# Graph attention: three PSUM banks each for spread logits and weighed sums, and the rescaling exponent as a ninth row

### What does this kernel compute?

```python
h = (x @ W).reshape(n, H, F)
a_src = jnp.sum(h * att_src[None], axis=-1)
a_dst = jnp.sum(h * att_dst[None], axis=-1)
e = jax.nn.leaky_relu(a_src[src] + a_dst[dst], 0.2)
m = jax.ops.segment_max(e, dst, num_segments=n)
ex = jnp.exp(e - m[dst])
denom = jax.ops.segment_sum(ex, dst, num_segments=n)
alpha = ex / (denom[dst] + 1e-16)
msg = h[src] * alpha[..., None]
out = jax.ops.segment_sum(msg, dst, num_segments=n)
```

### What was edited?

The weighed sums rotate over three PSUM banks instead of two, and the spread logits over three instead of four (bank 5 changes sides). The exponents of the first bucket's rescaling, which had their own small instructions on a tile `fm` and their own semaphore `s_f`, become row 8 of the tile `lg` of the group's edge logits and pass through the same instructions. The copy of the next old maximum moves behind the leaky ReLU.

```diff
-SP_BANKS = (0, 1, 4, 5)
+SP_BANKS, WT_BANKS = (0, 1, 4), (2, 3, 5)
...
-        lg = Y[:, o3:o3 + GR * 2 * H].rearrange("p (s h) -> p s h", s=GR)
+        lg = Y[:, o3:o3 + (GR + 1) * 2 * H].rearrange("p (s h) -> p s h", h=2 * H)
...
-                        act.activation(group_at(k)[:, :, D:W3], lower, ACT.Exp).then_inc(s_ex, 1)
-                        act.wait_ge(s_f, k + 1)
-                        act.activation(f_x[:, 0:H], f_e[:, 0:H], ACT.Exp).then_inc(s_fx, 1)
+                        act.activation(group_at(k)[:, :, D:W3], lower[:, 0:GR, :], ACT.Exp).then_inc(s_ex, 1)
+                        act.activation(f_x, lower[:, GR, :], ACT.Exp).then_inc(s_fx, 1)
...
-                if c > 1:
-                    pe.wait_ge(s_add3, c - 1)
-                pe.matmul(ps[:, 2 + c % 2, 0:W3], ohb[:, c % OHR, :], group_at(c // GR)[:, c % GR, 0:W3],
+                n = len(WT_BANKS)
+                if c >= n:
+                    pe.wait_ge(s_add3, c - n + 1)
+                pe.matmul(ps[:, WT_BANKS[c % n], 0:W3], ohb[:, c % OHR, :], group_at(c // GR)[:, c % GR, 0:W3],
...
-                link.begin(dve.tensor_tensor(lg[:, :, 0:H], own[:, :, 0:H], group_at(k)[:, :, D:W3], ALU.add))
-                link.begin(dve.tensor_tensor(fm[:, 0:H], old_m[:, 0:H], d_t, ALU.add))
-                link.begin(dve.tensor_tensor(fm[:, H:2 * H], m_t, d_t, ALU.add))
-                link.begin(dve.tensor_copy(lg[:, :, H:2 * H], own[:, :, H:2 * H]))
+                e0, e1 = lg[:, 0:GR, 0:H], lg[:, 0:GR, H:2 * H]
+                link.begin(dve.tensor_tensor(e0, own[:, :, 0:H], group_at(k)[:, :, D:W3], ALU.add))
+                link.begin(dve.tensor_tensor(lg[:, GR, 0:H], old_m, d_t, ALU.add))
+                link.begin(dve.tensor_tensor(lg[:, GR, H:2 * H], m_t, d_t, ALU.add))
+                link.begin(dve.tensor_copy(e1, own[:, :, H:2 * H]))
                 link.ended()
-                dve.tensor_tensor(lg[:, :, H:2 * H], lg[:, :, H:2 * H], own[:, :, 0:H], ALU.add).then_inc(s_l0, 1)
-                link.begin(dve.scalar_tensor_tensor(fm, fm, 0.2, fm, ALU.mult, ALU.max))
-                if next_t is not None:
-                    link.begin(dve.tensor_copy(old_m[:, 0:H], tile_at(max_l, next_t, H)))
+                dve.tensor_tensor(e1, e1, own[:, :, 0:H], ALU.add).then_inc(s_l0, 1)
                 dve.wait_ge(s_l0, k + 1)
                 link.begin(dve.scalar_tensor_tensor(lg, lg, 0.2, lg, ALU.mult, ALU.max))
+                if next_t is not None:
+                    link.begin(dve.tensor_copy(old_m, tile_at(max_l, next_t, H)))
                 link.ended()
-                link.begin(dve.tensor_tensor(lg[:, :, H:2 * H], lg[:, :, H:2 * H], lg[:, :, 0:H], ALU.max))
-                dve.tensor_tensor(f_e[:, 0:H], fm[:, 0:H], fm[:, H:2 * H], ALU.subtract).then_inc(s_f, 1)
-                link.ended()
+                link(dve.tensor_tensor(lg[:, :, H:2 * H], lg[:, :, H:2 * H], lg[:, :, 0:H], ALU.max))
                 dve.tensor_tensor(lower, lg[:, :, 0:H], lg[:, :, H:2 * H], ALU.subtract).then_inc(s_e, 1)
```

More of the change, by code:

```diff
@@ L279, in program @@
         o3 += GR * H
-        lg = Y[:, o3:o3 + GR * 2 * H].rearrange("p (s h) -> p s h", s=GR)
-        o3 += GR * 2 * H
-        lower = Y[:, o3:o3 + GR * H].rearrange("p (s h) -> p s h", s=GR)
-        o3 += GR * H
+        lg = Y[:, o3:o3 + (GR + 1) * 2 * H].rearrange("p (s h) -> p s h", h=2 * H)
+        o3 += (GR + 1) * 2 * H
+        lower = Y[:, o3:o3 + (GR + 1) * H].rearrange("p (s h) -> p s h", h=H)
+        o3 += (GR + 1) * H
         red = Y[:, o3:o3 + 4 * H].rearrange("p (s h) -> p s h", s=4)
         o3 += 4 * H
-        old_m, fm, f_e, f_x = (Y[:, o3 + 2 * H * k:o3 + 2 * H * (k + 1)] for k in range(4))
-        o3 += 8 * H
+        old_m, f_x = (Y[:, o3 + H * k:o3 + H * (k + 1)] for k in range(2))
+        o3 += 2 * H
         assert o3 <= NT * D
@@ L987, in _ @@
                         logit_rows(i + 1)
-            act.wait_ge(s_f, NGR + 1)
+            act.wait_ge(s_f, 1)
             act.activation(ex_l, t_l, ACT.Exp).then_inc(s_fx, 1)
@@ L1937, in added @@
                     dve.wait_ge(s_add3, c)
-                dve.tensor_tensor(tile_at(A, t, W3), tile_at(A, t, W3), ps[:, 2 + c % 2, 0:W3], ALU.add).then_inc(s_add3, 1)
+                dve.tensor_tensor(tile_at(A, t, W3), tile_at(A, t, W3), ps[:, WT_BANKS[c % len(WT_BANKS)], 0:W3], ALU.add)\
+                    .then_inc(s_add3, 1)
             def lowered(k, t, next_t):
@@ L1967, in rescaled @@
                     dve.wait_ge(s_add3, GR * k)
-                f4 = f_x[:, 0:H].rearrange("p (h o) -> p h o", o=1).broadcast_to([P, H, F])
+                f4 = f_x.rearrange("p (h o) -> p h o", o=1).broadcast_to([P, H, F])
                 link.begin(dve.tensor_tensor(a_t.rearrange("p (h f) -> p h f", f=F), a_t.rearrange("p (h f) -> p h f", f=F), f4,
@@ L1971, in rescaled @@
                 a_d = A[:, bass.ds(t, 1), D:W3].rearrange("p o h -> p (o h)")
-                link.begin(dve.tensor_tensor(a_d, a_d, f_x[:, 0:H], ALU.mult))
+                link.begin(dve.tensor_tensor(a_d, a_d, f_x, ALU.mult))
                 link.ended()
             tiles = {0: group_buckets(mybir.EngineType.DVE, 0)}
-            link(dve.tensor_copy(old_m[:, 0:H], tile_at(max_l, tiles[0][0], H)))
+            link(dve.tensor_copy(old_m, tile_at(max_l, tiles[0][0], H)))
             for i in range(NGR + 2):
```

### What does the profiler show before the change?

One profiled execution on the slowest core, in us unless ns is written; L12 is line 12 of the kernel. 1 busy time (PEld: TensorE's weight loads), 2 busy tenths in 40 slices (PEclk: granted clock), 3 DMA queues, 4 the chain that ended last, 5 costly groups with the idle time before them and its releaser, 6 DMA issues.

```text
span 8044.3 us, 101845 instructions
## 1 busy us (share of the span) xinstructions
PE 6426.8 (80%) x25150; PEld 3767.7 (47%) x25150; DVE 4884.6 (61%) x16458; ACT 2406.7 (30%) x7382; POOL 5130.1 (64%) x5401
## 2 busy tenths in 40 slices
PE   8987878879888888888887777747888868888881
PEld 5554555534444444444443333314555546666660
DVE  7876666644344444444443444455777768888888
ACT  4760111112111111011110000001222248888885
POOL 4776777710277776777776777737777756666650
PEclk9998899989899999899997676758999989999995
DMA  1003333343455555455556555544333355555561
GB/s 56 3 18 94 106 106 105 106 92 122 139 153 157 158 158 141 135 158 158 159 158 141 158 157 158 158 111 118 111 111 111 112 120 172 173 172 174 175 162 64
DMA packets 517464, 1033.06 MB, mean 128 GB/s; under 512 B 109303, under 2 KB 302620, under 8 KB 516766
## 3 DMA queue, kind: packets, MB, share of 16 engines
q0 software_dynamic: 252160, 659.72, 31.3%
q1 hardware_dynamic: 157246, 263.62, 9.1%
q10 hardware_dynamic: 107488, 103.21, 3.7%
HBM read 795.05 MB, written 231.10 MB: 128 GB/s over the span
## 4 chain that ended last, share of the span: by engine, by line
PE 48%; DMA 16%; issue 13%; DVE 11%; POOL 9%; ACT 1%; DVEq 1%; SPq 0%; ACTq 0%; POOLq 0%
PE ps L1050 18%; DMA g<-rel_d,edges 13%; POOL g L687 7%; PE ps L1261 5%; PE ps L1228 4%; PE ps L1413 3%; PE ps L1401 2%; DMA g<-rows_d,edges 2%; POOL slots_d L673 2%; PE ps L1098 2%; DVE AY L1938 2%; DVE AY L1693 2%; PE ps L1039 1%; PE ps L1100 1%; PE ps L1391 1%
## 5 line engine op out<-in xcount | busy, mean ns | idle before, releaser
L687 POOL DMA_INDIRECT g<-rel_d,edges x2496 | 2364.0, 947 | 1314.4 <-DMA rel_d<-g 489.6
L1693 DVE TENSOR_TENSOR AY<-AY,ps 128x256 f32 (+1 forms) x4160 | 1744.9, 419 | 2332.5 <-PE ps L1050 2311.1
L1050 PE MATMUL ps<-g,rows 128*128 128x256 f32 (+1 forms) x4160 | 1469.9, 460 | 612.6 <-DMA g<-rel_d,edges 217.1
L1050 PE MATMUL ps<-g,oh 128*128 128x256 f32 (+1 forms) x4160 | 1466.0, 460 | 375.2 <-issue 127.7
L1050 PEld LDWEIGHTS ps<-g,rows 128*128 128x128 f32 x4160 | 766.3, 214 | 1323.3 <-DVE oh L1676 598.7
L1050 PEld LDWEIGHTS ps<-g,oh 128*128 128x128 f32 x4160 | 788.6, 216 | 959.2 <-issue 428.8
L687 POOL DMA_INDIRECT g<-rows_d,edges x832 | 797.9, 959 | 358.9 <-issue 140.1
L687 POOL DMA_INDIRECT g<-in_x,edges x832 | 788.3, 947 | 282.7 <-PE ps L1050 165.5
L1261 PE MATMUL ps<-AY,turned 128*128 128x512 f32 x1568 | 762.4, 610 | 0.9 <-ACT turned L714 0.9
L714 ACT ACTIVATE wt<-ps 128x512 f32<-128x512 f32 (+1 forms) x450 | 251.0, 559 | 1531.8 <-PE ps L1261 1505.2
L1676 DVE TENSOR_SCALAR oh<-col,edges 128x128 f32<-128x128 f32 x2080 | 626.8, 302 | 54.0 <-issue 50.2
(11 more groups left out here) (389 smaller groups left out, 8820.7 us busy)
## 6 DMA issues: line engine op xcount, KB each, us to landing
rel_d<-wt ACTq DMA_DIRECT2D x392, 256.0 KB, 2.4
wt<-lanes_d SPq DMA_DIRECT2D x104, 512.0 KB
AY<-marks_d SPq DMA_DIRECT2D x104, 512.0 KB, 4.1
rel_d<-g SPq DMA_DIRECT2D x49, 1024.0 KB, 4.4
g<-rel_d,edges POOLq DMA_INDIRECT x2496, 2.8
marks_d<-oh SPq DMA_DIRECT2D x104, 256.0 KB, 2.3
marks_d<-rows SPq DMA_DIRECT2D x104, 256.0 KB, 2.3
g<-in_x,edges POOLq DMA_INDIRECT x832, 2.7
```

Of the source, the lines that this page charges most:

```text
L687: pool.indirect_dma_start(out=g[:, j, 0:width], out_offset=None, in_=table, in_offset=bass.IndirectOffsetOnAxis(ap=edges[:, word, c:c + 1] ...
L1050: pe.matmul(sum_slot(order, j), one_hot_at(j % OHS), g[:, j, 0:width], start=True, stop=True).then_inc(s_mm, 1)
L1693: dve.tensor_tensor(tile_at(A, t, width), tile_at(A, t, width), sum_slot(order, j), ALU.add)\
```

### How fast was the old version?

| what | value |
|---|---|
| time, median of 3 runs | 8055.72 us (8055.51 to 8056.4) |
| profiled execution, its own time | 8046.14 us |
| span of the profiled execution | 8044.3 us |
| first and last start of the sums (line 1413), us from the span's start | 6577.2 and 7868.0 |
| 7200 to 7400 us, busy of 200 us: PE, DVE, ACT, POOL | 172.35, 168.78, 166.56, 123.26 |
| granted TensorE clock, 7200 to 7400 us | 0.97 of full speed |

### What did the forecast say?

The prediction took attention, 1291 us for 104 groups, to be bound by VectorE, TensorE and ScalarE waiting on one another in a ring, none full. 8055.7 - 113 (waits) - 10 (ninth row) gave about 7930 us, between 7875 and 8005.

### Faster or slower?

The kernel now needs 1.3% less time.

| what | before | after |
|---|---|---|
| time, median of 4 runs | 8056.06 us | 7953.99 us |
| lowest and highest | 8055.51 and 8061.77 us | 7950.61 and 7959.84 us |
| ratio of the times, 95% interval | | 0.9872, 0.9855 to 0.9890 |
| span of the profiled execution | 8044.3 us | 7950.1 us |
| first to last sum in attention | 6577.3 to 7868.0, 1290.7 us | 6589.6 to 7773.7, 1184.1 us |

The kernel became 102 us faster. In the two profiled executions the pipeline of attention lost 106.6 us. What lies ahead of it came out 12 us longer, though its code is the same; across the six profiles of this study the first sum began between 6577 and 6590 us, so this is scatter.

The account below looks back on a forecast made before the run.

Parts of the forecast that it names:

- The wait that goes, and where it pays: TensorE's sums wait 1.5 us a group for additions; most goes with a third bank, paying only where VectorE waits for TensorE.
- 80% of 1.36 us: VectorE's waits for own logits (0.72 us a group) and spreads (0.64 us) were to shrink by about 1.1 us a group.
- the own logits still need the last maximum: In attention, the reason given why some of VectorE's 0.72 us a group wait for the own logits stays.
- the ring: In attention, VectorE, TensorE and ScalarE, each busy 83 to 86% of a stretch, hold one another up; 12.4 us a group.
- The ninth row, counted as 10 us saved: Dropping two rescaling instructions of 158 and 154 ns was to save 0.1 us a group, about 10 us.
- the two dropped instructions fill gaps: The instructions of 158 and 154 ns overlap neighbours and fill gaps between dependent ones, so only 0.1 us a group counts.
- the 113 us that were forecast: Total gain in attention from VectorE waiting less for TensorE, about 1.1 us a group over 104 groups.
- Fewer banks for the spreads: Three spread banks cost little, as TensorE rarely leads reductions by three chunks; a 0.4 us a group loss would give 8095 us.

### Why was the prediction right, and where it missed?

The main cause is the third PSUM bank for the weighed sums. With two, TensorE waited 1.5 us a group for VectorE to add the sum of two chunks before, and could hardly lead it. With three this wait is 0.23 us, and VectorE's waits for TensorE fell from 1.36 to 0.45 us a group. The banks alone made the kernel take 7947.7 us (0.9869 of the kernel before beside it), the ninth row with its moved copy alone 8066.4 us (1.0018); both together 7954.0 us (0.9872). The prediction of 7930 us named this path, and the time lay 24 us above it, within its range.

**The wait that goes, and where it pays.** The prediction read the wait of the sums as one that pays only where VectorE waits for TensorE. That is what the trace shows after: the sums' wait fell by 1.25 us a group, but the period, from one group's own logits to the next's where the clock did not fall, by 0.88 us (12.28 to 11.40), close to the 0.91 us by which VectorE's waits fell. The Trainium skill's page Perfetto Trace Analysis says, under Optimizing Tensor Performance, Matmuls, that independent groups of matmuls should rotate through different banks so that the emptying of one overlaps the next. This trace agrees: a third bank in the rotation took these 1.25 us a group from the wait.

**How much of it: 80% of 1.36 us.** It was 67%, 0.91 us a group. The prediction's reason for what stays was that the own logits still need the last maximum. That step failed: in the changed kernel TensorE does not idle ahead of the own logits. What held the ring was ScalarE. It copies the next group's gathered logits only behind several weighed chunks, and then the rows that TensorE turns them into; TensorE waits 0.78 us a group for the first copy and 0.4 us for the second, and the own logits come after. With both copies moved ahead these waits went, VectorE's wait for the own logits fell from 0.43 to 0.21 us a group, and the period from 11.40 to 10.99 us (which of the two copies held it more was not taken apart). The time stayed at 7951.5 us, as the clock fell more often. Only in that kernel does TensorE idle ahead of the own logits, 0.5 us a group.

**The ninth row, counted as 10 us saved.** This step had the wrong sign. The prediction itself said that the two dropped instructions fill gaps, and still counted 0.1 us a group for them; they freed nothing. The copy of the next old maximum, moved behind the leaky ReLU, holds up the maximum that follows, and VectorE's stage that turns own logits into exponents, which lies in the ring, grew from 1.41 to 1.49 us. At 0.08 us in 104 groups that is 8 us lost. With the copy put back ahead of the ReLU the stage took 1.41 us again and the period went from 11.40 to 11.32 us.

**What the prediction left out: TensorE's clock.** Before, 29 of 100 groups held a stretch at half clock and took 12.75 us (median) instead of 12.28 us; after, 5 of 101. From the first to the last sum there are 103.9 groups, so the period accounts for 103.9 x 0.88 = 91 us of the 106.6 us that the pipeline lost, with the 8 us of the copy already taken off: the waits gave some 99 us, less than the 113 us that were forecast. The other 15 us lie mostly in the groups with half clock (29 x 0.47 = 14 us). The forecast had no term for them, so that it came within 24 us is in part luck.

**Fewer banks for the spreads.** The prediction took them as nearly free, and they were: in the whole run of the changed kernel the spreads waited once, for 0.3 us, on a reduction, and the kernel with the banks alone has no wait of that kind among its waits between 6900 and 7600 us.

Not settled is why the clock falls less often in the changed kernel than in the kernel before and in the one with ScalarE's copies moved ahead; only what it costs was shown.

### What carries over to other kernels?

Where two engines hand buffers back and forth, look up which step of the other engine frees the buffer: with two banks the leader may be one step ahead, with three two steps, and such a lead may hide a long instruction sequence on the leader (here 1.75 us of own logits a group; not shown apart from the rest). Price a removed instruction by the start of the next dependent one, not by its own duration: here two instructions of some 155 ns each had stood in a gap, and taking them out gained nothing, while a copy moved into a chain of dependent instructions cost 0.08 us each time. Whether the follower itself waits decides what a removed wait is worth: here 1.25 us a group of the leader's wait gave 0.88 us. After a ring is opened, look for the next one, and check the clock before counting its period as time.

### What did the runs show of the hardware?

Behind the start of the pipeline, TensorE's granted clock fell to its lower level (0.5 of full speed in the records, 1.2 instead of 2.4 GHz) 144 times in the six profiles. Of these falls, 140 began at one place of the period, between 0.9 and 3.2 us after the start of the own logits, 16 narrow matmuls that take 1.75 to 1.95 us. The other four, between 7721 and 7739 us, came during a TensorE wait of 2.7 or 4.5 us or less than 1 us behind one of 2.0 or 3.3 us.

How often the clock fell depended on the schedule around it: 116 us at half clock before, 20 us in the changed kernel, 140 us with the ninth row and its moved copy alone, 41 us with the banks alone, 41 us with the copy put back, and 191 us with ScalarE's copies moved ahead, where TensorE pauses 0.5 us just before the own logits. The Trainium skill's page TensorE: Matmul & The Clock Gate says in Part 1 that "the default state is throttled, and activity releases the throttle". The four falls beside long waits agree with that. Of the 140 the runs don't show it in the sum of TensorE's waits: between 6900 and 7600 us its listed waits add up to 87 us before and 87 us after, at 116 and 20 us of half clock, and to 40 us with the copies moved ahead, at 191 us. A sum over 700 us says nothing of what came just before a fall, so what sets these falls apart from their place in the period stays open.
